# Half-major order in the first expert layer, later list products, and a scale chain spread over the threshold rounds

## The edit

In the first layer of every expert the 32 products run with all 16 feature blocks of the first 512 tokens first, and then those of the second 512. The second layer waits for the first half of `mid` at its first block and for the rest at its fifth. For the first expert, four row blocks are transposed ahead of the layer, each into a bank of its own, and the other four between products 4 to 7; the second expert's list products stand before products 5, 7, ..., 19 in place of 2, 4, ..., 16. The scale chain of the first layer's weights runs two steps a round in rounds 24 to 29, and the weights' maxima move from rounds 10 to 25 to rounds 5 to 20.

```diff
+        def xe_bank(e, c):
+            early = isinstance(e, int) and e == 0 and c < CT // 2
+            return banks[c] if early else banks[c % 2]
...
-            for f in range(F):
-                if first:
+            for j in range(2 * F):
+                half, f = j // F, j % F
+                if first and half == 0:
                     nc.tensor.wait_ge(w_lo_ready, f + 1)
-                for half in range(2):
-                    j = 2 * f + half
-                    if first and j % 2 == 0 and 2 <= j < 2 + 2 * LN:
-                        pe_list(1, (j - 2) // 2, in_fc2, LIST_BANK[1])
-                    if j < 2:
-                        nc.tensor.wait_ge(xtr_moved, e * CT + (half + 1) * (CT // 2))
...
+                if first and j in LATE_XE_AT:
+                    pe_xe_t(0, LATE_XE_AT[j])
+                if first and j in SECOND_LIST_AT:
+                    pe_list(1, SECOND_LIST_AT[j], in_fc2, LIST_BANK[1])
+                if f == 0:
+                    nc.tensor.wait_ge(xtr_moved, e * CT + (half + 1) * (CT // 2))
...
-            nc.tensor.wait_ge(mid_ready, (e + 1) * (2 * F))
+            nc.tensor.wait_ge(mid_ready, e * (2 * F) + F)
             nc.tensor.wait_ge(w_lo_ready, (2 * e + 2) * F)
             if first:
                 nc.tensor.wait_ge(got_ready, 2)
             for c in range(CT):
+                if c == CT // 2:
+                    nc.tensor.wait_ge(mid_ready, (e + 1) * (2 * F))
...
+        SECOND_LIST_AT = {5 + 2 * n: n for n in range(LN)}
+        FIRST_XE_AT = 9
+        LATE_XE_AT = {4 + n: CT // 2 + n for n in range(CT // 2)}
...
-            for c in range(CT):
+            for c in range(CT // 2):
                 pe_xe_t(0, c)
             pe_expert(0)
...
-        EARLY_MAX = {10 + f: f for f in range(F)}
-        EARLY_RED = 10 + F
+        EARLY_MAX = {5 + f: f for f in range(F)}
+        EARLY_RED, EARLY_SCALE = 5 + F, 24
...
+                    if isinstance(e, int) and e == 0 and j + 1 in LATE_XE_AT:
+                        move_xe(0, LATE_XE_AT[j + 1])
...
+            first_scale = w_scale_parts(0, 0)
             for r in range(BITS):
...
+                if r >= EARLY_SCALE:
+                    next(first_scale, None)
+                    next(first_scale, None)
...
-            w_scale(0, 0)
+            for _ in first_scale:
+                pass
...
-                    f, cols = j // 2, slice((j % 2) * 512, (j % 2 + 1) * 512)
+                    f, cols = j % F, slice(j // F * 512, (j // F + 1) * 512)
...
+                        if j + 1 in LATE_XE_AT:
+                            xe_lo(0, LATE_XE_AT[j + 1])
...
-                        if j == 2 * LN + 1:
+                        if j == 2 * LN + 5:
                             list_take(1, LIST_BANK[1])
...
-                if f >= F - CT:
-                    xe_lo(0, f - (F - CT))
+                if f == FIRST_XE_AT:
+                    for c in range(CT // 2):
+                        xe_lo(0, c)
```

More of the change, by code:

```diff
@@ L615, in pe_tile @@
                 ins.then_inc(tr_ready, 1)
+        def xe_bank(e, c):
+            early = isinstance(e, int) and e == 0 and c < CT // 2
+            return banks[c] if early else banks[c % 2]
         def pe_xe_t(e, c):
             nc.tensor.wait_ge(xe_in[c % 4], e * 32 + 16 * (c // 4 + 1))
-            if not (isinstance(e, int) and e == 0 and c < 2):
+            if not (isinstance(e, int) and e == 0 and c < CT // 2):
                 nc.tensor.wait_ge(xtr_moved, e * CT + c - 1)
             for k in range(K):
-                ins = nc.tensor.transpose(banks[c % 2][:, k * P:(k + 1) * P], xe_row[c % 4][:, k * P:(k + 1) * P],
+                ins = nc.tensor.transpose(xe_bank(e, c)[:, k * P:(k + 1) * P], xe_row[c % 4][:, k * P:(k + 1) * P],
                                           ident)
@@ L662, in pe_expert @@
-            nc.tensor.wait_ge(mid_ready, (e + 1) * (2 * F))
+                if first and j in LATE_XE_AT:
[4 more added lines that the diff above has]
+                    nc.tensor.wait_ge(xtr_moved, e * CT + (half + 1) * (CT // 2))
+                if not (first and j < 4):
+                    nc.tensor.wait_ge(mid_f32_ready, e * (2 * F) + j - 3)
@@ new lines, in pe_expert @@
+                if j == 3 and more:
+                    nc.tensor.wait_ge(got_ready, 1 if first else e + 2)
+                for k in range(K):
+                    for a, b in PARTS:
+                        ins = nc.tensor.matmul(banks[4 + j % 4][:, :], fc1_hl[:, a, f, k, :],
+                                               xe_t[:, b, k, half * 512:(half + 1) * 512],
+                                               start=(k == 0 and (a, b) == (0, 0)),
+                                               stop=(k == K - 1 and (a, b) == (1, 0)))
@@ L663, in pe_expert @@
+                ins.then_inc(mid_pre, 1)
+            nc.tensor.wait_ge(mid_ready, e * (2 * F) + F)
             nc.tensor.wait_ge(w_lo_ready, (2 * e + 2) * F)
@@ L943, in move_xe @@
                 for k in range(K):
-                    ins = nc.scalar.activation(xe_t[:, 0, k, c * P:(c + 1) * P], banks[c % 2][:, k * P:(k + 1) * P],
+                    ins = nc.scalar.activation(xe_t[:, 0, k, c * P:(c + 1) * P],
+                                               xe_bank(e, c)[:, k * P:(k + 1) * P],
                                                ACT.Copy, scale=nw_s[:, k:k + 1])
@@ L955, in act_expert @@
                     nc.scalar.activation(mid_f32[j % 4], banks[4 + j % 4][:, :],
-                                         ACT.Gelu, bias=fc1_bias[par][:, j // 2:j // 2 + 1],
+                                         ACT.Gelu, bias=fc1_bias[par][:, j % F:j % F + 1],
                                          scale=scales[:, 4:5]).then_inc(mid_f32_ready, 1)
+                    if isinstance(e, int) and e == 0 and j + 1 in LATE_XE_AT:
+                        move_xe(0, LATE_XE_AT[j + 1])
                     for f in FC2_SPLIT_AT.get(j, ()):
@@ L1304, in w_reduce, with w_scale_parts @@
                 v.sem_inc(max_in, 1)
-            def w_scale(e, layer):
+            def w_scale_parts(e, layer):
                 step, done = (fc1_scale_step, fc2_scale_step)[layer], [0]
@@ L1318, in w_scale @@
                     link(ins())
+                    yield
                 if layer == 0:
                     link(v.tensor_tensor(sc[4], sc[1], small[:, 19:20], ALU.mult))
+                    yield
                     link(v.scalar_tensor_tensor(sc[13], sc[10], small[:, 21:22], sc[11], ALU.mult, ALU.add))
+                    yield
                     for ins in pow2(sc[13], sc[6], sc[7], sc[12]):
                         link(ins())
+                        yield
                 else:
@@ L1329, in w_scale @@
                 v.sem_inc(scale_ready, 1)
+            def w_scale(e, layer):
+                for _ in w_scale_parts(e, layer):
+                    pass
             def xe_lo(e, c):
@@ L1335, in xe_lo @@
                     cols = slice(c * P, (c + 1) * P)
-                    ins = v.scalar_tensor_tensor(xe_t[:, 1, k, cols], banks[c % 2][:, k * P:(k + 1) * P],
+                    ins = v.scalar_tensor_tensor(xe_t[:, 1, k, cols], xe_bank(e, c)[:, k * P:(k + 1) * P],
                                                  nw_s[:, k:k + 1], xe_t[:, 0, k, cols], ALU.mult, ALU.subtract)
```

## What the kernel has to compute

```python
gates, idx = jax.lax.top_k(probs.T, cap)          # cap = 1024 tokens for each of 8 experts
xe = xn[idx]
hmid = jnp.einsum('ech,efh->ecf', xe, fc1_w) + fc1_b[:, None, :]   # 512 -> 2048
hmid = jax.nn.gelu(hmid, approximate=False)
ye = jnp.einsum('ecf,ehf->ech', hmid, fc2_w) + fc2_b[:, None, :]   # 2048 -> 512
weighted = (ye * gates[..., None]).reshape(-1, h)
out = jnp.zeros((T, h), x.dtype).at[flat_idx].add(weighted)
gate_sums = jnp.zeros((T, 1), x.dtype).at[flat_idx].add(gates.reshape(-1, 1))
out = out / jnp.maximum(gate_sums, 1e-09)
```

## The kernel as it stood

| | |
|---|---|
| median of 3 runs | 3702.71 us (3701.93 to 3705.81) |
| profiled execution | 3704.43 us, its span 3702.0 us |
| mean granted TensorE clock | 0.975 of full |
| TensorE matmuls busy (PE) | 3438.4 us, 93% |
| VectorE busy (DVE) | 2322.7 us, 63% |
| ScalarE busy (ACT) | 1669.8 us, 45% |
| GpSimd busy (POOL) | 226.6 us, 6% |

### Its profile

The page is one execution under the profiler, slowest core; times in us unless marked ns, Lnnn a source line. Parts: engine busy times, 40 slices in busy tenths (PEclk is TensorE's granted clock), DMA queues, the critical chain, the costliest instruction groups (busy, mean ns, idle before and its releaser), DMA issues.

```text
span 3702.0 us, 170314 instructions
## 1 busy us (share of the span) xinstructions
PE 3438.4 (93%) x69009; PEld 2422.8 (65%) x69009; DVE 2322.7 (63%) x9214; ACT 1669.8 (45%) x7877; POOL 226.6 (6%) x182
## 2 busy tenths in 40 slices
PE   7999999999999999999788854999999999999998
PEld 6999999999999999999644422444444444444444
DVE  6666666666666666666665568767666666666561
ACT  2555555555555555555466633323232332332230
POOL 1000000000000000000000000120111111110101
PEclk9999999999999999999899976999999999999999
DMA  2000000000000000000034432131322222222211
GB/s 82 10 10 9 10 10 9 10 10 9 10 10 9 10 10 9 10 10 9 27 125 157 159 128 72 64 88 59 81 63 77 68 72 71 68 74 66 75 54 23
DMA packets 118166, 177.82 MB, mean 48 GB/s; under 512 B 75305, under 2 KB 75305, under 8 KB 109234
## 3 DMA queue, kind: packets, MB, share of 16 engines
q1 hardware_dynamic: 99378, 126.25, 9.6%
q0 software_dynamic: 18688, 50.34, 6.5%
HBM read 126.20 MB, written 50.35 MB: 48 GB/s over the span
## 4 chain that ended last, share of the span: by engine, by line
PE 84%; ACT 6%; DVE 5%; issue 4%; DVEq 0%; DMA 0%; ACTq 0%; POOLq 0%; SPq 0%; POOL 0%
PE bank L516 38%; PE bank L675 18%; PE bank L657 18%; PE bank L558 5%; PE bank L601 3%; ACT arena L797 3%; ACT arena L803 1%; ACT arena L857 1%; PE bank L623 1%; ACT arena L835 1%; DVE arena L1351 1%; PE bank L576 1%; DVE arena L1431 0%; DVE arena L1067 0%; DVE arena L1094 0%
## 5 line engine op out<-in xcount | busy, mean ns | idle before, releaser
L516 PE MATMUL bank<-arena 128*128 128x32 f16 x49152 | 1405.4, 177 | 52.3 <-ACT arena L803 2.5
L516 PEld LDWEIGHTS bank<-arena 128*128 128x128 f16 x49152 | 1302.9, 96 | 172.9 <-ACT arena L803 113.2
L1011 DVE TENSOR_TENSOR_SCAN bank<-arena 128x32 f32<-128x32 f32 x2048 | 477.0, 233 | 530.3 <-ACT arena L797 513.6
L675 PE MATMUL bank<-arena 128*128 128x512 f16 x3072 | 675.1, 379 | 2.2 <-DVE arena L1465 2.2
L657 PE MATMUL bank<-arena 128*128 128x512 f16 x3072 | 671.9, 381 | 3.8 <-issue 3.8
L797 ACT ACTIVATE arena<-bank 128x16 f32<-128x16 f32 x2048 | 382.4, 187 | 636.5 <-PE bank L516 636.3
L657 PEld LDWEIGHTS bank<-arena 128*128 128x128 f16 x3072 | 298.7, 98 | 369.9 <-issue 12.2
L675 PEld LDWEIGHTS bank<-arena 128*128 128x128 f16 x3072 | 295.5, 97 | 356.7 <-DVE arena L1465 2.7
L558 PE MATMUL bank<-arena 128*128 128x64 bf16 x10240 | 465.2, 192 | 0.0
L1019 DVE TENSOR_TENSOR arena<-arena 128x16 f16<-128x16 f32 x2048 | 360.3, 176 | 138.1 <-ACT arena L807 0.4
L803 ACT ACTIVATE arena<-bank 128x16 f16<-128x16 f32 x2048 | 378.4, 185 | 141.2 <-DVE bank L1011 0.5
(11 more groups left out here) (200 smaller groups left out, 2351.8 us busy)
## 6 DMA issues: line engine op xcount, KB each, us to landing
arena<-fc_t_dram SPq DMA_DIRECT2D x64, 1024.0 KB, 9.1
arena<-x_scan_dram SPq DMA_DIRECT2D x128, 128.0 KB, 2.2
arena<-x_feat_dram POOLq DMA_DIRECT2D x16, 1024.0 KB, 6.3
out_dram<-arena SPq DMA_DIRECT2D x64, 256.0 KB, 2.0
xn_rows<-arena SPq DMA_DIRECT2D x64, 256.0 KB, 2.0
arena<-d_dram SPq DMA_DIRECT2D x1, 2048.0 KB, 7.7
arena<-fc_b_dram SPq DMA_DIRECT2D x8, 256.0 KB, 9.8
arena<-wh_t_dram SPq DMA_DIRECT2D x1, 1024.0 KB
```

Source lines behind the costliest of these rows:

```text
L516: ins = nc.tensor.matmul(step_sums(par, m, s), w[:, k, m * P:(m + 1) * P], step_states(h, k), start=False, stop=False, skip_group_check=True)
L675: ins = nc.tensor.matmul(banks[2 + c % 2][:, :], mid[:, a, f, c * P:(c + 1) * P], fc2_hl[:, b, f, :], start=(f == 0 and (a, b) == (0, 0)), ...
L1011: v.tensor_tensor_scan(step_v(j).rearrange("p c w -> p (c w)"), gate[:, c, :].rearrange("p c w -> p (c w)"), zl[par][:, s, c, :].rearrange ...
```

## On the chip

New time over old: 0.9902, so faster.

| | before | after |
|---|---|---|
| median | 3703.64 us (3701.93 to 3705.81, 4 runs) | 3666.99 us (3666.22 to 3667.54, 4 runs) |
| ratio, 95% interval | | 0.9902 (0.989 to 0.9914): faster by 1.0% |
| span of the profiled execution | 3702.0 us | 3664.9 us |
| mean granted TensorE clock | 0.975 | 0.978 |

What follows compares the result with a forecast made beforehand. Where the change acts, TensorE was taken to bound the kernel only in part, waiting for VectorE. Savings of 6 (start), 11.4 (first layer), 18.8 (boundaries) and 0.3 (scale chain) sum to 36.5 us: 3666 us, range 3659 to 3678.

Steps and rivals of the forecast that it cites:

- The wait for the last middle activation: Layer boundaries: TensorE's waits, 16.6 us in seven experts and 2.2 in the last, go; 18.8 us saved.
- The second expert's list: First expert's first layer: the list's wait of 13.8 us goes, within a net saving of about 11.4 us.
- VectorE should just keep up: First expert's first layer: VectorE has some 83 us of work, against 91.7 us forecast for TensorE's products.
- The start: First expert: with four banks, row blocks no longer queue for two; first product near 2276.7, about 6 us earlier.
- for issue: A 3.8 us TensorE wait, added to the list's 13.8 as an upper comparison for the first layer's 11.4 us saving.
- The scale chain: Its steps hold VectorE about 1.5 us ahead of 2244.99 and lengthen six rounds by about 0.2 each: 0.3 us net.

## Looking back

### Why the prediction was right, and which terms were off

The cause of the measured gain, 3703.64 to 3666.99 us, is that TensorE no longer waits for VectorE in two places, as the prediction said: 16.6 us of waits for the last middle activation at the boundaries of seven experts, and 13.8 us for the second expert's list. The earlier start of the first expert's products is worth 0.75 us at the end of that layer, measured against a kernel with all eight row blocks ahead of it, and the shorter scale chain 1.0 us.

**The wait for the last middle activation.** With only the second layer's wait put back to the whole of `mid`, the kernel took 3689.98 us, and TensorE waited again at all eight boundaries between the layers. From the first expert's second layer to the end, the kernel before took 1313.48 us, the changed one 1295.21 and the one with the wait put back 1314.86: about half of the gain, 18.3 us, lies there, and it goes when this wait alone is put back. Of the 18.8 us that the prediction summed from the waits in the profile of before, 2.2 belong to the first expert and 16.6 to these seven boundaries. Each in fact cost a little more than its wait of 2.45 us: 2.67 us at the second expert's. Of the 0.22 us more, 0.05 is that the transposes behind the pause took 0.49 us and not 0.44, and 0.17 that without a pause they begin 0.17 us ahead of the end that the profile gives for the last product.

**The second expert's list.** With each list product put back to where only one product stands between it and its chunk of VectorE work, the kernel took 3682.57 us, TensorE waited 13.9 us for them (13.8 in the kernel before), and the time from the first gather to the second layer was 122.42 us, against 106.63 in the changed kernel and 122.76 before. The loop there was: product, Gelu on ScalarE, split and chunk on VectorE, list product on TensorE, with only one product of 2.6 us to cover it. With four products to cover it the wait is zero; whether fewer would do was not tried.

**The failed step: "VectorE should just keep up".** The prediction gave the first expert's first layer 91.7 us from its first product to its last, and no wait behind it. The products took 89.3 us (it had put 3 us each for the list products and the late transposes, which took 1.6 and 1.8), but TensorE then waited 5.2 us, and its clock was low for the block after that, 11.61 us in place of 10.55. VectorE did keep up by its amount of work: from the first product to the second layer it was busy for 81.3 of 95.3 us, where the prediction had put 83. It lost 5.9 us waiting for GpSimd: the change takes the list behind product 21 and not 17, just ahead of the scale of the second weights, and GpSimd's program has the four gathers that need the list in front of the maximum that the scale needs. With the maximum put ahead of the gathers, both waits disappeared and the second layer started 6.7 us earlier; the kernel took 3660.49 us in place of 3666.99. The prediction looked at how much each engine had to do, and not at the order of the fourth engine's program, though the diff shows the list being taken at a new place.

The Trainium skill, in "PSUM — Partial Sum Buffer", section "Engine vs sequencer instructions", says that GpSimd's queue is strictly first in, first out. The trace agrees: the maximum ran at 2345.80, 0.03 us behind the last of the four gathers; moved ahead of them, it ran 7.55 us before the first.

**The start.** The prediction said that the first product would start 6 us earlier for four blocks in banks of their own. Its own terms give less, since four blocks at 1.4 us from 2271.72 end at 2277.3, 5.4 us earlier. The product started 5.6 us earlier, counted from the first gather. But that was worth far less at the end of the layer: with all eight blocks ahead, the second layer started only 0.75 us later than in the changed kernel, because the products that start earlier run at the lower clock (granted 0.53 over their first 5.6 us, and 0.86 over the first 3.5 us behind all eight blocks), which is 2.1 us, and because the late blocks' transposes take 0.44 us a block inside the layer. The prediction had charged the low clock and the transposes to the layer, so its sum holds, but it credited the start with a gain that these two mostly take back.

**A misread wait.** The prediction set a wait of 3.8 us "for issue" beside the layer's savings. That wait lay near the seventh expert's first product, not in this layer, and is still there with 4.0 us. The sum did not rest on it.

**The scale chain.** The prediction said 0.3 us net. From the first threshold round to the step behind the chain it was 56.39 us before and 55.36 after, 1.03 less: the 30 rounds became 0.61 us longer in all, not 1.2, and the tail 1.64 us shorter. No run undid this part, but in all five kernels that have it the stretch is 55.33 to 55.36 us.

That the sum came within 1 us of the median is luck, by offset: 19.6 us forecast for the first expert (6, 11.4 and its boundary's 2.2) and 16.1 measured; 16.6 forecast behind it and 18.3 measured; 0.3 and 1.0 for the scale chain. Another 1.65 us of the two profiled spans went ahead of the threshold rounds, in code that did not change. No run isolates that; among five kernels that are alike up to there, the first round began between 2184.75 and 2189.47 us, and in the kernel before at 2188.60, so it is no more than such executions differ by.

### What to carry to other kernels

When a consumer needs only part of a producer's result for its first tiles, let the producer make that part first and wait for that part alone: it took 2.4 to 3.1 us off each of seven boundaries between layers, and neither engine did less. When a step is fed back through three engines, place its consumer as many products later as the loop is long. And when a step is moved in one engine's program, look at what every other engine's program has behind the wait on it: an independent step that stands in line behind that wait, as the maximum did behind the gathers, moves too.

### What the hardware showed that was not expected

Starting TensorE's products earlier brought them to a lower clock, which took back 2.1 of 4.58 us of earlier start (late transposes took another 1.8). The products behind four blocks of transposes and a pause of 2.48 us ran at 0.53 of the full clock for 5.6 us; behind eight blocks, with pauses of at most 1.24 us, they had 0.86 over the first 3.5 us. Whether the transposes or the pause made the difference, no run shows. The Trainium skill, in "TensorE: Matmul & The Clock Gate", section "HAM oscillation — how this bites in real kernels", describes waits for transfers between bursts of matmuls that send the clock back to its lower level. The trace agrees for a wait with another cause: behind the new wait of 5.2 us the granted clock was 0.91 over 12.3 us, and the first block of the second layer took 11.61 us, and 10.55 where the wait had gone. The price varies: behind a wait of 5.15 us in the kernel with all eight blocks ahead, that block took 13.07 us, at a granted clock of 0.80 over 13.1 us.
